# Two tiles per loop iteration instead of one in the attention phase of a decoder kernel

### Which function is being tuned?

```python
x = x + _L0_attn_ref(_layernorm(x), sink_bias, Wq, bq, Wk, bk, Wv, bv, Wo, bo)      # 8 heads of 16, 2 KV heads, window 32
x = x + _L0_xattn_ref(_layernorm(x), ctx_1024, ctx_1024, wq, bq, wk, bk, wv, bv, wo, bo)  # 16 heads of 8, softmax over 120
x = x + _L0_ffn_ref(_layernorm(x), router_w, gate_up_w, down_w, shared_gate_w, shared_up_w, shared_down_w)

def _L0_ffn_ref(...):
    logits = jnp.einsum('btc,ec->bte', x, router_w)
    top_vals, top_idx = jax.lax.top_k(logits, TOP_K)
    gates = jax.nn.sigmoid(top_vals)
    ...
    return moe + shared
```

### What does the change do?

The loop runs over pairs of steps and holds the body of a step twice, for `2 * pair` and `2 * pair + 1`; it does so on PE, ACT, DVE and POOL alike. It begins at step 6 instead of 5, so that it holds an even number of steps (6 to 61, 28 iterations); step 5 is written out. The order of instructions on each engine stays. The halving of `w_down` on GpSimd, tied to step `LOOP_FROM - 1`, moves from the end of step 4 to the end of step 5.

```diff
-LOOP_FROM, LOOP_TO = 5, TILES - 2
+LOOP_FROM, LOOP_TO = 6, TILES - 2
...
             for i in range(FIRST_STEP, LOOP_FROM):
                 body(i)
-            with eng.Fori(LOOP_FROM, LOOP_TO) as i:
-                body(i)
+            with eng.Fori(LOOP_FROM // 2, LOOP_TO // 2) as pair:
+                for half in range(2):
+                    body(pair * 2 + half)
             for i in range(LOOP_TO, LAST_STEP + 1):
                 body(i)
```

### What did one profiled run look like?

How to read it: one execution, slowest core, us unless ns; L and a number is a source line. 1 busy time by engine, 2 the same in 40 slices (tenths; PEclk the granted TensorE clock), 3 DMA queues, 4 the chain that set the end, 5 groups by cost and what they waited for, 6 DMA issues and landing times.

```text
span 1130.9 us, 40204 instructions
## 1 busy us (share of the span) xinstructions
PE 966.9 (85%) x11750; PEld 699.8 (62%) x11751; DVE 891.6 (79%) x2556; ACT 729.7 (65%) x2268; POOL 562.2 (50%) x1174
## 2 busy tenths in 40 slices
PE   4889999999999999999999999999997588888810
PEld 2567666666666676766676666666665356656610
DVE  2589999999999999999999999999886344544448
ACT  3677777777777777777777777777763144444400
POOL 1245455544455544555554555444543177777730
PEclk9999999999999999999999999999998599999965
DMA  5000000000000000000000000000010233333349
GB/s 174 11 16 21 21 18 21 21 18 23 19 18 23 18 19 23 18 21 21 18 21 21 18 22 20 18 23 18 14 48 20 69 105 102 104 105 102 104 155 320
DMA packets 69215, 55.15 MB, mean 49 GB/s; under 512 B 10433, under 2 KB 63425, under 8 KB 69185
## 3 DMA queue, kind: packets, MB, share of 16 engines
q1 hardware_dynamic: 50944, 31.58, 10.0%
q0 software_dynamic: 8704, 17.91, 4.8%
q10 hardware_dynamic: 9536, 5.30, 1.6%
HBM read 32.66 MB, written 24.20 MB: 50 GB/s over the span
## 4 chain that ended last, share of the span: by engine, by line
PE 46%; DVE 21%; issue 18%; DMA 3%; SPq 2%; DVEq 2%; ACT 1%; POOL 1%; POOLq 0%; ACTq 0%
DVE max_x L744 6%; PE PS L403 6%; PE PS L371 6%; PE PS L359 6%; PE PS L537 4%; PE PS L383 3%; PE PS L483 3%; DVE t_x L776 2%; PE PS L471 2%; PE PS L488 2%; PE PS L492 2%; PE PS L408 2%; PE PS L559 2%; DMA made_rows<-rows_out,rows_in 2%; DVE tn_x L781 2%
## 5 line engine op out<-in xcount | busy, mean ns | idle before, releaser
L962 POOL TENSOR_SCALAR var_ln<-mv_ln 128x1 f32<-128x1 f32 x192 | 36.6, 191 | 301.4 <-DVE mv_ln L736 296.8
L1012 POOL DMA_INDIRECT made_rows<-rows_out,rows_in x144 | 138.1, 959 | 65.1 <-issue 38.8
L998 POOL DMA_INDIRECT sent_rows<-rows_sent,row_i x128 | 130.9, 1023 | 61.2 <-issue 42.0
L751 DVE TENSOR_TENSOR z_x<-PS,max_x 128x960 f32<-128x960 f32 x128 | 148.0, 1157 | 2.4
L596 ACT ACTIVATE e_x<-PS 120x512 f32<-120x512 f32 x256 | 145.6, 635 | 6.0 <-PE PS L371 5.7
L371 PE MATMUL PS<-pack_first,z_x 128*120 128x128 f32 x1024 | 147.5, 277 | 2.4 <-DVE z_x L751 2.4
L744 DVE TENSOR_REDUCE max_x<-PS 128x8 f32<-128x960 f32 x128 | 147.2, 1150 | 2.7 <-PE PS L359 2.5
L359 PE MATMUL PS<-k_x,q_x 32*128 32x480 f32 x512 | 139.3, 620 | 1.9 <-ACT z_s L607 1.9
L371 PEld LDWEIGHTS PS<-pack_first,z_x 128*120 128x120 f32 x1024 | 115.0, 138 | 14.9 <-issue 12.3
L965 POOL TENSOR_TENSOR rstd_ln<-var_ln,minus_half 128x1 f32<-128x1 f32 x192 | 106.7, 556 | 29.8 <-POOL var_ln L962 29.0
L607 ACT ACTIVATE z_s<-PS,nmax_s 128x63 f32<-128x63 f32 x512 | 111.7, 329 | 13.8 <-DVE nmax_s L763 8.0
(11 more groups left out here) (145 smaller groups left out, 2249.0 us busy)
## 6 DMA issues: line engine op xcount, KB each, us to landing
rows_in<-sent_rows SPq DMA_DIRECT2D x144, 64.5 KB, 1.9
back<-made_rows SPq DMA_DIRECT2D x32, 256.0 KB, 5.9
X<-x SPq DMA_DIRECT2D x64, 64.0 KB, 1.8
out<-X ACTq DMA_DIRECT2D x32, 128.0 KB, 5.6
ctx_now<-ctx SPq DMA_DIRECT2D x64, 60.0 KB, 1.8
made_rows<-rows_out,rows_in POOLq DMA_INDIRECT x144, 2.3
w_up<-gate_up SPq DMA_DIRECT2D x1, 2048.0 KB, 7.8
sent_rows<-rows_sent,row_i POOLq DMA_INDIRECT x128
```

The source lines that it names most:

```text
L751: nc.vector.tensor_tensor(z_x[:, part, :].rearrange("p (b h) k -> p b h k", b=2), SC[1 - half][:, :, 0:4 * SK].rearrange("p b (h k) -> p b ...
L998: nc.gpsimd.indirect_dma_start(sent[:, :], bass.IndirectOffsetOnAxis(row_i[:, s:s + 1], 0), rows_sent[:, s, :], None).then_inc(S["f_sent"] ...
L1012: nc.gpsimd.indirect_dma_start(made[:, :], bass.IndirectOffsetOnAxis(rows_in[:, u, a, D:W].bitcast(U32), 0), rows_out[:, u, a, :], None).t ...
```

### How long did it take before?

| | |
|---|---|
| time, median of 3 runs | 1132.41 us (1131.51 to 1133.24) |
| time of the profiled execution / its span | 1132.77 us / 1130.9 us |
| busy, share of the span | PE 85%, PEld 62%, DVE 79%, ACT 65%, POOL 50% |
| from 217 to 600 us (in the loop) | 383 us: PE busy 363.45, DVE 350.41, ACT 297.50, POOL 194.17 us; granted clock 1.00 |
| chain that ended last, by engine | PE 46%, DVE 21%, issue 18%, DMA 3% |
| instruction queues q8 and q14, packets | 15 and 16 over the span; none from 140 to 800 us |
| load of a tile of X (64 KB), issue to landing | 1.8 us, median |

### What was expected?

The prediction took the VectorE-TensorE exchange in the attention loop, 13.0 us per tile, as the bound. Removed back edges gave 29 x 0.03 = 0.9 us, so 1132.4 - 0.9 = 1131.5 us, range 1129 to 1149 us.

### Did it help?

The edit saved 0.51% of the run time.

The change made the kernel faster by half a per cent: 1125.73 us, median of 5 runs (1124.81 to 1128.12), beside a median of 1133.24 us for the kernel before on the same chip; the ratio over the runs, which is not that of the two medians, is 0.9949, 95% interval 0.9936 to 0.9963, so 4.2 to 7.3 us. The profiled execution took 1125.73 us; its span is 7.2 us shorter than before.

A forecast was written before the change was run, and what follows sets the result against it.

The forecast's parts named there:

- the path that sets the end: Attention phase: waits run from the last cross-attention subtraction through X, TensorE's matmuls and router to VectorE's copy; tile 13.0 us.
- TensorE's matmuls run over their back edge without a gap: TensorE's loop: its instructions already follow each other without a gap over the back edge.
- 0.03 us for a removed back edge: VectorE's loop: the 0.40 us gap lies almost wholly in slack; 29 x 0.03 = 0.9 us saved.
- a step held to be written out: Unrolled step, X to copy of the logits: 81.45 - 74.11 = 7.34 us, against 7.37 us in the loop.
- The code fetch: Doubled loop body leaves instruction memory, each pass waits: 13 us (1145 us), or 39 us on VectorE (1171 us); slower: 0.34.
- the register work in front of the first instruction of a pass: VectorE's back edge: register work before an iteration's first instruction shows as 0.40 us of idle at rowmax.

### Why was the prediction wrong?

The forecast was 1131.5 us, no measurable change, with a range from 1129 us; it took 1125.73 us.

**Where the change acts.** The prediction put the path that sets the end on the exchange between VectorE and TensorE at the copy of the logits, and said that TensorE's matmuls run over their back edge without a gap. The exchange is the place: with VectorE's loop alone in pairs the kernel took 1125.62 us (ratio 0.9934, 0.991 to 0.9958), a mean of 12.874 us for a tile in the loop instead of 12.981; with all other engines' loops in pairs and VectorE's not it took 1130.75 us (ratio 0.999, 0.9976 to 1.0004). TensorE's back edge isn't quite free: counted from X, VectorE's last addition of cross-attention, TensorE's router product ends at 7.24 us before the change, with a back edge in every tile; after it, at 7.29 us in the first tile of a pair, behind the back edge, and at 7.21 us in the second. That is one reason why the first tile of a pair gains nothing.

**The step that failed: 0.03 us for a removed back edge.** A back edge is the jump from the end of a pass to the start of the next. The prediction compared the stretch from X to the copy of the logits in the loop (7.37 us) with that of a step held to be written out (7.34 us) and took the difference for the whole effect of taking a tile out from behind a back edge; multiplied by 29 it made 0.9 us. Measured, a pair of tiles takes 25.79 us instead of 25.96, so one removed back edge is worth 0.17 us (0.16 us on the mean); the stretch with the loop fell by 4.45 us from the kernel before, and beside a kernel whose loop starts at the same step with one tile per pass by 5.1 us (740.81 to 735.68).

**The reference was the loop's first pass.** The stretch used as a reference begins in the last written-out step, but its rowmax and its copy of the logits belong to the loop's first pass, which is entered without a back edge and has the register ops of every pass. VectorE's loop is set up at 78.9 us, just ahead of that rowmax at 79.19 us (L209 is the loop's line), and a register add lies between TensorE's product and the copy as in the rest of the loop:

```profile
L209 DVEq MOVE  x1: 44/44/44, 78.9 to 78.9; - x1
```

```profile
81.00 0.34 PE PS L408 x2
81.34 0.03 issue
81.36 0.04 DVEq L231
81.41 0.04 issue
81.45 0.09 DVE logit L769
```

So the comparison removed the back edge and kept the register add. A step that is written out stands behind the loop in the same trace:

```profile
828.00 0.28 DVE L811 TENSOR_TENSOR X<-PS,xb_x 128x128 f32<-128x128 f32 x1
...
835.24 0.17 DVE L769 COPY logit<-PS 128x16 f32<-128x16 f32 x1 [0.32 <-PE PS L408]
835.34 1.15 DVE L751 TENSOR_TENSOR z_x<-PS,max_x 128x960 f32<-128x960 f32 x1
```

There it takes 7.24 us from X to the copy and 7.34 us to z_x, the subtraction that VectorE issues next, 0.18 us less than the 7.52 us of the loop: close to what a removed back edge turned out to be worth. The other half of a tile, from z_x to the next X, is shorter in written-out steps as well (68.84 to 74.11, 5.27 us, beside 5.46 us in the loop), but pairs don't gain that: after the change it is still 5.46 us (609.05 to 614.51).

**The main cause.** Two paths into VectorE's subtraction z_x were nearly level, and the change shortened both in every second tile. Counted from X, the last addition of cross-attention, before the change:

- The back edge's path: 0.39 us of idle, rowmax, then max_x, which ends at 7.39 us, and z_x 0.13 us later, at 7.52 us.
- The product's path: TensorE's router product ends at 7.24 us; the register add that holds the wait for it must run before the copy of the logits, which starts at 7.35 us; z_x could follow it 0.14 us later, at about 7.49 us.

Without the back edge only the second path is left: 0.03 us gained. That is the size that the prediction had, and for the gap alone, with the register add left in place, it was right. But in a pair the second tile finds its counts in registers, so the copy holds the wait itself and starts 0.04 us behind the product's end instead of 0.11, with z_x 0.10 us behind it; z_x then starts at 7.35 us. In the first tile of a pair, with the back edge and the register add, it starts at 7.55 us. Runs with one tile per pass show it: with the back edge moved to a place where VectorE waits anyway and the register op held in front of the copy, a tile took 12.953 us; with the wait on the copy and the back edge left, 12.989 us; with both, 12.842 us and 1123.37 us on the whole (ratio 0.993, 0.9904 to 0.9955); before it was 12.981 us, with the change 12.901. The first pass of the loop, entered without a back edge, shows the same: with the register add z_x starts 7.48 us behind X (74.11 to 81.59), with the wait on the copy 7.36 us (74.16 to 81.52). So fewer passes aren't what makes the kernel faster: the change works through both the place of the gap and the register op behind the wait. The prediction had named the register work in front of the first instruction of a pass and taken the rest of the body as unchanged; VectorE's single register ops at the line that issues waits fell from 4 to 3 per tile.

**The code fetch.** The prediction's strongest way to slower, a doubled body that no longer stays in an engine's instruction memory, did not come about: from 140 to 800 us the instruction queues move nothing after the change either, and a tile with the back edge takes 12.94 us, no more than before. The Trainium skill, "Runtime: NRT & Kernel Launch", section "Instruction fetch mechanics", speaks of a fetch stall at a taken branch to a page that isn't held; no run here shows such a stall with bodies of this length.

**The rest of the gain in the profile.** Of the 7.2 us between the spans, 2.03 us lie ahead of the first copy of the logits, in code that is the same. In the profiles of eight kernels that copy starts at 68.74, 66.71, 68.85, 66.56, 68.31, 65.30, 68.79 and 66.76 us. Before the change four matmuls of the cross scores take 1.97 us at 40.97 us, after it 1.07 us at 40.00 us:

```profile
40.97 1.97 PE L359 MATMUL PS<-k_x,q_x 32*128 32x480 f32 x4
```

```profile
40.00 1.07 PE L360 MATMUL PS<-k_x,q_x 32*128 32x480 f32 x4
```

With VectorE's loop alone in pairs the copy starts at 68.85 us, with only the loop's start moved at 68.31 us, both with the same written-out steps as the change. So these 2 us aren't shown to belong to the change; that they are chance of the start-up is argued and not shown. With only the loop's start moved the whole time also fell a little (1130.07 us, ratio 0.9979, 0.9965 to 0.9992), though the stretch with the loop grew by 0.7 us; so a part of the change's gain may lie outside the loop for a reason that stays open. The Trainium skill, "TensorE: Matmul & The Clock Gate", section "Part 1: The HAM clock gate (the "warmup" mystery)", says that the point at which the array's clock rises differs from run to run of the same kernel. No run here shows that as the cause: the granted clock from 40 to 44 us is 1.00 (the level of 2.4 GHz) in both profiles, though the same matmuls take 1.97 us in one and 1.07 us in the other.

### What carries over to other kernels?

A gap that seems to lie in slack is worth the distance to the next path, and that path has to be followed instruction by instruction, with the sequencer's own entries in the chain of waits: a register op that holds a semaphore's wait puts its own time behind the signal. In a hardware loop look at what computes the counts of the waits on the critical hand-over, have them ready earlier so that the instruction itself holds the wait, and put the back edge where the engine waits anyway. A piece of a trace used as a reference should be checked for what it is: whether register ops of the loop stand in it, and whether a second place gives the same number.

### What was not expected of the hardware?

- Register ops take 40 ns singly and 46 to 53 ns fused on VectorE's sequencer. When one of them holds the wait, the copy starts 0.11 to 0.12 us behind the end of the matmul instead of 0.04 us. A separate semaphore instruction that holds the wait in a written-out step costs nearly as much, 0.10 us instead of 0.03.
- A back edge on VectorE shows as 0.39 us of idle before the change and 0.42 to 0.44 us after, but 0.28 us when the same one-tile loop merely starts one written-out step later, with the same instructions. The difference lies between the branch and the first register op of the next pass. In that kernel TensorE's first matmul of a pass came 0.50 us behind the start of the last four transposes instead of 0.45 us. So the cost of a back edge changed with the place of the loop in the code; what in that place does it stays open. The Trainium skill, "Advanced Engine Details and Errata", section "Control Flow Timing", gives about 108 ns for a compare and branch; here the trace's entry for that instruction on VectorE takes 50 to 67 ns before the change, and the idle time of the back edge, which also holds the register ops at a pass's end and start, is 0.28 to 0.44 us.
